# Linear attention: another order in the first pair, and the experts' first tiles prepared beside the last three pairs

### What does this kernel compute?

```python
def _L0_conv_ref(x, w_qkv, w_out, b_out):           # x: (8, 64, 32, 32), 8 heads of 32
    qkv = einsum('bchw,oc->bohw', x, w_qkv).reshape(b, 3, HEADS, DIM, n)
    q, k, v = qkv[:, 0], qkv[:, 1], qkv[:, 2]
    k = softmax(k, axis=-1)                         # over the 1024 positions
    context = einsum('bhdn,bhen->bhde', k, v)
    o = einsum('bhde,bhdn->bhen', context, q).reshape(b, HEADS * DIM, h, w)
    return einsum('bchw,oc->bohw', o, w_out) + b_out[None, :, None, None]

def _L0_ffn_ref(x, Wg, bg, W1, b1, W2, b2):         # 8192 tokens, 64 channels, 8 experts, hidden 256
    top_w, top_i = top_k(xf @ Wg + bg, 2)
    top_w = softmax(top_w)                          # spread to w_dense: (tokens, 8)
    return sum(w_dense[:, e:e+1] * (gelu(xf @ W1[e] + b1[e]) @ W2[e] + b2[e]) for e in range(8))

x = x + _L0_conv_ref(_ln_c(x), ...)
t = to_tokens(x)
t = t + _L0_ffn_ref(_ln_t(t), ...)                  # then three more layers of a mixer and experts
```

### What does the change do?

- First pair: the product for the router and three `fill` products stand between the first keys and the first turn, the second keys ahead of the second turn, and the turn of x ahead of the third turn. VectorE keeps the router ahead of the first turn's copy. The columns of `ident` and `router` in the weights move behind `rank`, so that `fill` reads no column that is written.
- Pair 1 (the second): `on`, `in`, `front` and `center` of tile 0 are issued in it. Pair 2: `square`, `root` (the first part of `invert`), `finish` (its rest) and `back` of tile 0.
- Pair 3 (the last): `copy`, `rank`, `weigh` and `turn` of tile 0, `on`, `in`, `front`, `center` and `root` of tile 1, and three ups. `finish` of tile 1 stands behind its last additions.
- Eight ups instead of six are issued ahead of the first down product, in layer 0 alone. The banks of the early units are other ones.

```diff
--- before.py
+++ after.py
@@ -55,7 +55,7 @@
 def columns():
 
     sizes = [("center", P), ("mean64", P), ("eps5", 1), ("eps6", 1), ("eps10", 1), ("eps11", 1),
-             ("ident", P), ("router", R * E), ("ones64", P), ("m_avg", C), ("pairs", P), ("heads", P), ("rank", E),
+             ("ones64", P), ("m_avg", C), ("pairs", P), ("heads", P), ("rank", E), ("ident", P), ("router", R * E),
              ("l0_wkT", 256), ("l0_wvT", 256), ("l0_wq", 128), ("l0_woT", 128), ("l0_bo", 1),
              ("l1_wT", C), ("l1_b", C)]
     for name, blocks in HIDDEN.items():
...
@@ -165,8 +165,8 @@
         loaded = count("loaded")
         loaded_norm = count("loaded_norm")
         loaded_rest = count("loaded_rest")
-        FIRST, NORM = COLS["L0_bg"][0], COLS["ident"][0]
-        TURN = W[:, NORM:NORM + P + R * E]
+        FIRST, NORM, IDENT = COLS["L0_bg"][0], COLS["ones64"][0], COLS["ident"][0]
+        TURN = W[:, IDENT:IDENT + P + R * E]
         pairs_of = x_dram.rearrange("(q r) c s -> q (r c) s", r=R)
         stored = count("stored")
         ln_centered = count("ln_centered")
...
-        def deep_experts(block, layer, before, renorm=False, out=None, room=0, early=None):
+        def deep_experts(block, layer, before, renorm=False, out=None, room=0, early=None, given=6):
...
-            GIVEN = 6
...
@@ -985,7 +984,7 @@
                     def transpose(p):
                         behind("turn", p - 1)
                         pe.wait_ge(g_split.sem, g_split.at(p + 1))
-                        nc.tensor.transpose(PS[0:G * GW, out_of("turn"), 0:TOK], GATE.rearrange("p a e -> p (a e)"),
+                        nc.tensor.transpose(PS[0:G * GW, out_of("turn", p), 0:TOK], GATE.rearrange("p a e -> p (a e)"),
                                             w("ident")).then_inc(g_turned.sem, 1)
 
                     def prepare(what, p):
...
@@ -1038,7 +1037,7 @@
                     for t in range(NT):
                         for n in range(NBAT):
                             for u in range(t * NB + (n + 1) * BAT, t * NB + (n + 2) * BAT):
-                                if GIVEN <= u < NT * NB:
+                                if given <= u < NT * NB:
                                     up(u)
                             for b in range(n * BAT, (n + 1) * BAT):
                                 down(t, b)
...
@@ -1123,7 +1122,7 @@
                         v.scalar_tensor_tensor(cen, total.unsqueeze(3).to_broadcast([P, HALF, R, C]), -1.0 / C, by_rows,
                                                ALU.mult, ALU.add).then_inc(ln_taken.sem, 1)
 
-                    def invert(p):
+                    def root(p):
                         chain = Chain(dve, ln_newton, p * NEWTON + 2)
                         step = chain.step
                         dve.wait_ge(ln_squared.sem, ln_squared.at(p + 1))
...
@@ -1137,13 +1136,22 @@
                         step(v.tensor_scalar(INV.bitcast(I32), VAR.bitcast(I32), 1, None, ALU.arith_shift_right))
                         step(v.tensor_scalar(INV.bitcast(I32), INV.bitcast(I32), -1, RSQRT_MAGIC,
                                              ALU.mult, ALU.add))
+                        assert chain.n == KINDS + 3, chain.n
+
+                    def finish(p):
+                        chain = Chain(dve, ln_newton, p * NEWTON + 2 + KINDS + 3)
+                        step = chain.step
                         for n in range(3):
                             step(v.tensor_tensor(NEWT, INV, INV, ALU.mult))
                             step(v.scalar_tensor_tensor(NEWT, NEWT, -0.5, VAR, ALU.mult, ALU.mult))
                             step(v.scalar_tensor_tensor(INV, NEWT, 1.5, INV, ALU.add, ALU.mult))
                         v.tensor_tensor(by_image(CEN), by_image(CEN), over_channels(EXPERT_INV), ALU.mult)\
                             .then_inc(ln_scaled.sem, 1)
-                        assert chain.n == NEWTON - 2, chain.n
+                        assert chain.n == NEWTON - 2 - KINDS - 3, chain.n
+
+                    def invert(p):
+                        root(p)
+                        finish(p)
 
                     def rank(p, k):
 
...
@@ -1343,51 +1355,63 @@
 
                 pe.wait_ge(ln_scaled.sem, ln_scaled.at(0))
                 k_of(0, 0)
+                center_router(pe, "L0", 7)
+                fill(6, 3)
                 turn(0, 0)
+                k_of(0, 1)
                 turn(0, 1)
-                center_router(pe, "L0", 7)
-                k_of(0, 1)
+                turn_x(0)
                 for q in range(Q - 1):
                     turn(q, 2)
-                    turn_x(q)
+                    if q:
+                        turn_x(q)
                     turn(q, 3)
+                    if q == 1:
+                        pe.wait_ge(a_xt.sem, a_xt.at(q + 1))
+                        ahead("on", 0)
                     k_of(q + 1, 0)
                     sums(q)
                     turn(q + 1, 0)
+                    if q == 1:
+                        pe.wait_ge(ln_taken.sem, ln_taken.at(1))
                     context(q)
                     turn(q + 1, 1)
                     outward(q)
+                    if q == 1:
+                        ahead("in", 0)
                     k_of(q + 1, 1)
+                    if q == 1:
+                        pe.wait_ge(ln_taken.sem, ln_taken.at(2))
                     joined(q)
+                    if q == Q - 2:
+                        pe.wait_ge(a_pt.sem, a_pt.at((q + 1) * NU + 2))
+                        ahead("back", 0)
                     apply(q)
                 q = Q - 1
+                pe.wait_ge(ln_normed.sem, ln_normed.at(1))
                 turn(q, 2)
                 turn_x(q)
-                pe.wait_ge(a_done.sem, a_done.at(2))
-                ahead("on", 0)
-                ahead("in", 0)
-                turn(q, 3)
-                sums(q)
-                context(q)
-                ahead("back", 0)
-                outward(q)
-                ahead("on", 1)
-                pe.wait_ge(ln_normed.sem, ln_normed.at(1))
-                joined(q)
-                ahead("in", 1)
                 pe.wait_ge(loaded_rest.sem, loaded_rest.at(16))
                 ahead("up", 0)
+                turn(q, 3)
+                ahead("up", 1)
+                pe.wait_ge(a_xt.sem, a_xt.at(q + 1))
+                ahead("on", 1)
+                sums(q)
+                pe.wait_ge(ln_taken.sem, ln_taken.at(3))
+                context(q)
+                outward(q)
+                ahead("in", 1)
+                ahead("turn", 0)
+                pe.wait_ge(ln_taken.sem, ln_taken.at(4))
+                joined(q)
+                pe.wait_ge(g_rows.sem, g_rows.at(1))
+                ahead("up", 2)
                 apply(q)
-                ahead("up", 1)
-                pe.wait_ge(ln_taken.sem, ln_taken.at(4))
-                ahead("up", 2)
-                ahead("up", 3)
+                for u in range(3, 8):
+                    ahead("up", u)
                 pe.wait_ge(a_done.sem, a_done.at(Q * 2))
-                ahead("turn", 0)
-                ahead("up", 4)
-                ahead("up", 5)
                 ahead("back", 1)
-                pe.wait_ge(g_rows.sem, g_rows.at(1))
                 ahead("on", 2)
 
             def scalar(act, ahead):
...
@@ -1399,6 +1423,10 @@
                             act.wait_ge(a_turned.sem, a_turned.at(n - 1))
                         if u == 0 and q > 1:
                             act.wait_ge(a_b1copy.sem, a_b1copy.at(q - 1))
+                        if (q, u) == (2, 2):
+                            ahead("square", 0)
+                        elif (q, u) == (Q - 1, 2):
+                            ahead("copy", 0)
                         b, r = divmod(u, R)
                         nc.scalar.activation(PC[:, u % 2, :], wide(2 * (u % 2)), ACT.Exp, bias=NM[:, u:u + 1],
                                              accum_out=SUM[:, q % 2, r * 2 + b:r * 2 + b + 1])\
...
@@ -1406,19 +1434,17 @@
                     act.wait_ge(a_xturned.sem, a_xturned.at(q + 1))
                     nc.scalar.copy(XT, wide(6).rearrange("p (j r c) -> p j r c", r=R, c=C)).then_inc(a_xt.sem, 1)
                 act.preload_act_table(ACT.Gelu)
-                ahead("square", 0)
-                ahead("copy", 0)
                 act.wait_ge(loaded_rest.sem, loaded_rest.at(16))
                 ahead("up", 0)
                 ahead("up", 1)
                 ahead("bend", 0)
+                ahead("rows", 0)
                 ahead("square", 1)
-                ahead("up", 2)
-                ahead("up", 3)
-                ahead("rows", 0)
-                ahead("up", 4)
-                ahead("up", 5)
+                for u in range(2, 6):
+                    ahead("up", u)
                 ahead("copy", 1)
+                ahead("up", 6)
+                ahead("up", 7)
 
             def vector(dve, ahead):
                 v = nc.vector
...
@@ -1440,24 +1466,27 @@
 
```

(40 more changed lines are left out.)

### What did one profiled run look like?

The page is one execution under the profiler, slowest core; times in us unless marked ns, Lnnn a source line. Parts: engine busy times, 40 slices in busy tenths (PEclk is TensorE's granted clock), DMA queues, the critical chain, the costliest instruction groups (busy, mean ns, idle before and its releaser), DMA issues.

```text
span 1724.8 us, 49636 instructions
## 1 busy us (share of the span) xinstructions
PE 1590.1 (92%) x20700; PEld 720.6 (42%) x20700; DVE 950.3 (55%) x2175; ACT 875.6 (51%) x1198; POOL 522.5 (30%) x692
## 2 busy tenths in 40 slices
PE   6989999999999999898888879899999876999998
PEld 3543333333333333344777763333333432333332
DVE  4675555346674775601666656655452589555542
ACT  4235655655556345543545446555655600555564
POOL 0002322320000456401666662122323254222223
PEclk9999999999999999998999999999999898999999
DMA  6004332400001764276233421332522221232422
GB/s 268 25 7 94 66 83 51 96 29 25 1 1 57 174 159 106 69 288 232 84 122 114 135 88 53 71 78 51 98 52 50 25 24 37 50 69 61 108 56 68
DMA packets 83190, 143.31 MB, mean 83 GB/s; under 512 B 35512, under 2 KB 49976, under 8 KB 81936
## 3 DMA queue, kind: packets, MB, share of 16 engines
q1 hardware_dynamic: 83088, 142.03, 32.0%
HBM read 106.08 MB, written 25.44 MB: 76 GB/s over the span
## 4 chain that ended last, share of the span: by engine, by line
PE 41%; DVE 5%; issue 3%; POOL 1%; ACT 1%; DMA 1%; SPq 0%; POOLq 0%; DVEq 0%; ACTq 0%
PE PS L1031 13%; PE PS L1008 13%; PE PS L2204 5%; PE PS L2184 2%; DVE ARENA L2577 2%; PE PS L2178 1%; PE PS L2197 1%; PE PS L2191 1%; PE PS L2461 1%; PE PS L973 1%; DMA ARENA<-scratch_g 1%; POOL ARENA L2628 1%; DVE ARENA L2591 1%; PE PS L390 1%; PE PS L400 0%
## 5 line engine op out<-in xcount | busy, mean ns | idle before, releaser
L1092 ACT ACTIVATE ARENA<-PS,W 128x1024 f32<-128x1024 f32 x384 | 408.9, 1111 | 316.1 <-PE PS L1031 213.2
L947 POOL TENSOR_TENSOR ARENA<-ARENA 128x512 f32<-128x512 f32 x168 | 213.4, 1270 | 666.9 <-DVE ARENA L1204 666.7
L1008 PE MATMUL PS<-ARENA,W 64*128 64x512 f32 x1536 | 359.9, 606 | 5.7 <-DVE ARENA L1123 2.4
L1031 PE MATMUL PS<-ARENA,W 128*64 128x512 f32 x1536 | 350.8, 598 | 2.6 <-DVE ARENA L1204 2.6
L1204 DVE SCALAR_TENSOR_TENSOR ARENA<-PS,W,ARENA 128x512 f32<-128x512 f32 x192 | 144.1, 751 | 321.3 <-PE PS L1031 284.6
L1008 PEld LDWEIGHTS PS<-ARENA,W 64*128 64x128 f32 x1536 | 140.0, 186 | 170.7 <-issue 101.7
L1031 PEld LDWEIGHTS PS<-ARENA,W 128*64 128x64 f32 x1536 | 101.8, 136 | 240.1 <-issue 231.9
L663 POOL TENSOR_TENSOR ARENA<-ARENA 128x512 f32<-128x512 f32 x56 | 73.8, 1318 | 249.8 <-DVE ARENA L795 247.2
L2204 PE MATMUL PS<-ARENA 32*32 32x32 f32 x8448 | 103.6, 197 | 5.6 <-issue 5.4
L2461 PE MATMUL PS<-ARENA,W 128*128 (+1 forms) x144 | 75.1, 665 | 27.6 <-DVE ARENA L2577 26.2
L2204 PEld LDWEIGHTS PS<-ARENA 32*32 32x32 f32 x8448 | 92.9, 106 | 9.3 <-issue 6.2
(11 more groups left out here) (241 smaller groups left out, 2208.3 us busy)
## 6 DMA issues: line engine op xcount, KB each, us to landing
ARENA<-scratch_g SPq DMA_DIRECT2D x48, 768.0 KB, 12.0
ARENA<-scratch_g SPq DMA_DIRECT2D x80, 256.0 KB, 5.4
ARENA<-scratch_g SPq DMA_DIRECT2D x16, 512.0 KB, 8.4
W<-w_dram SPq DMA_DIRECT2D x1, 7299.5 KB, 21.3
ARENA<-XN SPq DMA_DIRECT2D x12, 512.0 KB, 3.0
ARENA<-XN SPq DMA_DIRECT2D x16, 256.0 KB, 8.7
scratch_x<-ARENA SPq DMA_DIRECT2D x8, 512.0 KB, 4.5
scratch_b<-ARENA SPq DMA_DIRECT2D x8, 512.0 KB, 3.7
```

Source lines behind the costliest of these rows:

```text
L947: nc.gpsimd.tensor_tensor(SUM[:, k, :], SUM[:, k, :], TMP[:, e % 2, :], ALU.add)\
L1008: last = mm(PS[:, (u % UPS) * R + r, :], w(layer + "_w1", b * 128, (b + 1) * 128, half(r)), XS[half(r), t % 2, :], start=True, stop=True)
L1031: last = mm(PS[half(r), out_of(e), :], w(layer + "_w2", b * C, (b + 1) * C), H[:, u % HS, r * T:(r + 1) * T], start=part == 0, stop=part = ...
L1092: f(H[:, u % HS, :], PS[:, at:at + R, :].rearrange("p a b -> p (a b)"), ACT.Gelu, bias=w(layer + "_b1", b, b + 1)).then_inc(e_gelu.sem, 1)
```

### What were the times without the change?

| | |
|---|---|
| median of 3 runs | 1729.26 us (1728.66 to 1731.98) |
| the profiled execution | 1726.56 us, its span 1724.8 us |
| granted TensorE clock, mean | 0.977 |
| TensorE busy | 1590.1 us (92%) |
| VectorE busy | 950.3 us (55%) |
| ScalarE busy | 875.6 us (51%) |
| GpSimd busy | 522.5 us (30%) |

### What did the forecast say?

TensorE was taken to bound the work ahead of the first down product only in part, with waits and a lowered clock. Terms -4 - 6 + 1 - 0.5 = -9.5 us, taken as 9, gave 1720.3 us, range 1715.5 to 1726.0.

### Did it help?

The edit hardly moved the run time (-0.38%).

With the change the kernel takes 1723.21 us (median of 6, 1719.39 to 1724.52), against 1730.12 us (1728.66 to 1731.98) before: a ratio of 0.9962, 95% interval 0.9951 to 0.9972, so 4.8 to 8.5 us less. The profiled execution took 1723.84 us. TensorE is busy 1590.6 us, as before.

What follows compares the result with a forecast made beforehand.

Steps and rivals of the forecast that it cites:

- The first pair, forecast 4 us off: First pair: second keys moved ahead of the second turn start about 34, next pair's keys near 42.5 instead of 46.65.
- The last pair, forecast 6 us off: Last pair with its tail: 21.5 us of full-clock work and 3 us of waits in the 30.56 us.
- the 2.41 us wait ahead of the early ups: Last pair, at 119.48: ends, as tile 1's front, center and gates no longer queue behind the pair's last additions.
- Tile 0, forecast 0.5 us off: First tile: earlier gates may save 0.5 us of its wait; behind it TensorE is full, the rest moves up unchanged.
- Two ups were taken to change only their place: Last pair: two early ups only change their place; no size of their own given.
- The middle pairs, forecast to grow by 1.0 us together: Two middle pairs: idle time takes 1.8 us of turns, but VectorE's finish (2.6 us) precedes a copy with 1.59 us slack.
- The slower way: Last three pairs: VectorE units enter the sums-to-apply chain, 3 us each, first pair's gain lost; slower by over 0.2%: 0.03.
- The sum: Whole change: -4 - 6 + 1 - 0.5 = -9.5 us, taken as 9 for imperfect overlap.

### Why the prediction came out as it did

The first pair is the main cause. With its part alone (second keys ahead of the second turn, turn of x ahead of the third turn, router and fill ahead of the first) the kernel took 1720.98 us against 1728.34, ratio 0.9957 (0.9943 to 0.9970), as much as with the whole change (0.9962, 0.9951 to 0.9972). With all the rest alone it took 1729.70 us, ratio 1.0007 (0.9998 to 1.0016). The products moved in the first pair were not tried one by one, so what each of them brings is not shown.

**The first pair, forecast 4 us off: right, 4.9 us.** The reason given also held: the second keys had stood behind a turn that waited for a copy on VectorE, and the maximum and exponential behind the keys were waited for with an idle TensorE. After the change TensorE turns the second unit and x in that time. The granted clock is 1.00 where it was 0.90, the mean of stretches at 2.4 and at 1.2 GHz. Without the three fill products the pair took 28.65 us, also at 1.00, so neither the gain nor the clock came from them. In that kernel TensorE was busy for 22.79 us of the pair and idle for 5.86, against 25.60 and 8.07 before: the clock gave 2.8 us and the waits 2.2. The clock's part is not certain in every execution. With the changed kernel started 8.2 us later, the same order and waits were followed by products at the lower clock, and the pair took 30.4 us.

**The last pair, forecast 6 us off: 3.5 us, the step that failed.** The forecast put 21.5 us of work at full clock and 3 us of waits into the stretch up to the first down product. It has 23.55 us of busy time and 3.52 us of waits. The waits were nearly right, and the 2.41 us wait ahead of the early ups did end, as forecast. The term that was wrong is the work at full clock: the granted clock was 0.87 there. Behind three waits of 1.62, 0.85 and 0.86 us in the chain, one up took 2.08 instead of 1.13 us and `apply` 2.75 instead of 1.93. With these gaps filled by products that nobody reads (6.7 us), the stretch ran at 1.00 and the same work took about 20.1 us (26.80 - 6.70), so that the lower clock cost some 3 us; but the stretch was no shorter (26.98 for 27.07 us), as the filling took the place of the gain. The three waits have these causes:

- 1.62 us: VectorE's `rank` stands ahead of the copy that frees `context`. The products of `sums` are issued up to 105.2, and the copy starts at 106.32, right behind the last of the 14 operations of `rank`. Before the change this wait was 0.59 us.
- 0.85 us: `outward` waits for VectorE's copies behind `context`. Before the change `back` of tile 0 stood between them and covered 0.66 us, and the wait was 0.28 us. `weigh` has no part in it, as it starts behind these copies (108.32).
- 0.86 us: `joined` waits for `center` of tile 1, which ends at 111.76.

**Tile 0, forecast 0.5 us off: 2.2 us more, the second step that failed.** Behind the first down product TensorE was taken to be full, so that the rest only moves up. The wait for the gates that stood there did end (1.18 us before), but two things came:

- Two ups were taken to change only their place, at no cost, and they were not neutral. `on` of tile 2 starts VectorE's chain for tile 1: `front`, then 14 operations of `rank`, then the first scaling, which frees the bank for `in` of tile 2. The kernel before had ups 6 and 7 behind `on` to cover it; the change moved them ahead of it, and TensorE waited 1.78 us. With these two ups put back behind `on` and all else as changed, the wait was gone and tile 0 ended 2.6 us earlier (153.2 for 155.8), 1.7 us of it by the clock.
- Four ups in tile 0 ran at the lower clock, 5.40 us instead of 3.70. This is no fixed cost of the change. With the rest of the change alone, and with the changed kernel started 8.2 us later, the same waits stood in the last pair and ahead of these ups, and they took 3.70 us. With the first pair's part alone and no fill products they took 5.40 us, with the last pair as it was before.

VectorE after the change, in the last pair and in tile 0:

```profile
106.00 0.17 DVE L1171 TENSOR_TENSOR ARENA<-ARENA 128x8 f32<-128x8 f32 x1
106.32 0.42 DVE L1491 COPY ARENA<-PS 128x256 f32<-128x256 f32 x1 [0.15 <-DVE ARENA L1171]
...
122.81 0.42 DVE L1120 TENSOR_REDUCE ARENA<-PS 128x4 f32<-128x256 f32 x1 [2.41 <-PE PS L972]
...
127.05 0.17 DVE L1171 TENSOR_TENSOR ARENA<-ARENA 128x8 f32<-128x8 f32 x1
127.58 0.75 DVE L1216 SCALAR_TENSOR_TENSOR ARENA<-PS,W,ARENA 128x512 f32<-128x512 f32 x1 [0.36 <-DVE ARENA L1171]
```

L1171 ends `rank`, L1491 is the copy behind `sums`, L1120 begins `front`, L1216 is the first scaling. The chain from 122.81 to 127.58 is nearly all operations of 0.17 to 0.23 us each on 8 to 64 elements. The Trainium skill, page "VectorE: DVE Perf Modes", section on the TRN2 errata, gives a float32 addition of two tensors of N elements (N + 151) / 0.96 ns. An estimate worked out from it is 166 ns for 8 elements and 224 ns for 64, nearly all of it fixed; this trace agrees, with 0.17 and 0.22 to 0.23 us for operations on two tensors of these sizes.

**The middle pairs, forecast to grow by 1.0 us together: 2.9 us.** The mechanism was partly right. Tile 0's turns were to fall into the middle pairs' idle time. They did not, since they stand in TensorE's stream where it was not waiting: busy time rose by 1.15 us in pair 1 (17.73 for 16.58) and by 0.34 in pair 2. `finish` did delay what is behind it, as forecast: `back` waited 1.00 us for it. Not forecast at all was ScalarE: `square` (0.63 us) in pair 1 and `copy` (0.59 us) in pair 2 stand ahead of the third exponential. In pair 1 TensorE's wait for that exponential grew from 0.34 to 0.86 us. After the change, timelines of ScalarE and TensorE:

```profile
74.44 0.63 ACT L1054 ACTIVATE ARENA<-ARENA 128x512 f32<-128x512 f32 x1 [8.58 <-DVE ARENA L1456]
74.98 1.10 ACT L1431 ACTIVATE ARENA<-PS,ARENA 128x1024 f32<-128x1024 f32 x1
```

```profile
76.22 1.09 PE L1301 MATMUL PS<-W,ARENA 128*128 128x128 f32 x8 [0.86 <-ACT ARENA L1431]
...
92.95 0.63 PE L980 MATMUL PS<-W,ARENA 128*128 128x128 f32 x4 [1.00 <-DVE ARENA L1148]
```

**The slower way.** The forecast's way to about 1733 us was that `rank`, `weigh`, `center` and `finish` put themselves into the chain of each of the last three pairs at 3 us each. They did stand in it, at 1.00 us in pair 2 and about 1.9 in the last pair (1.62 for 0.59, and 0.86), and that was too little to outweigh the first pair.

**The sum.** Forecast was 9.5 us up to the end of tile 0, stated as 9; the traces show 3.3 us there (3.8 with an earlier start). The measured 4.8 to 8.5 us lie between. So the forecast time of 1720.3 us was near the measured 1723.21 with its sum wrong by a factor of two and more, and in that it was lucky.

**What stays open** is the 1 to 4.7 us by which the measured gain exceeds the traced 3.8. The profiled execution before (1726.56 us) is itself below the lowest of the six other runs (1728.66), and the stages far behind the change do not last equally long from one execution to the next. The state-space stage from its first to its last segment product, before and after:

```profile
L2178 PE MATMUL PS<-W x64: 376/387/585, 804.2 to 1021.0; 92*128 x64
```

```profile
L2212 PE MATMUL PS<-W x64: 376/387/607, 800.4 to 1019.1; 92*128 x64
```

It took 216.8 us in the one and 218.7 in the other, with the same instructions: the lead of 3.8 us is 1.9 behind it. Over eight traces of this case the stage took 216.8 to 218.7 us, and in seven of them 217.8 or more; only the kernel before is below that. In the other kernels the whole time also departs from the trace, and not always to the same side: with the first pair's part alone tile 0 ended 4.0 us earlier and the whole took 5.2 to 9.9 us less, with the gaps filled it ended 4.4 us earlier and the whole took 2.2 to 5.7 us less. An attempt to tell a fixed saving in the later stages from such scatter, by starting the changed kernel 8.2 us later, gave 1735.40 us against 1728.99: 4.6 us behind at the end of tile 0, and 3.8 to 8.0 us in the whole. That shows no fixed saving, and it does not explain the rest. The Trainium skill, page "TensorE: Matmul & The Clock Gate", section "What's actually happening", says that the activity monitor runs free of the kernel and that one kernel therefore measures a varying number of slow products. The traces agree in so far as the same products behind the same waits ran at full clock in one of these kernels and at the lower one in another (3.70 and 5.40 us). No run here shows that this is what lengthened the stage.

### What carries over to other kernels?

Look first for a product that a slow partner engine needs and that stands behind one which itself waits: moving it one place forward, together with the turn of x and the router's product beside it, gave 4.9 us in a pair of 34, while spreading a dozen units over the rest brought nothing. Idle time of an engine is room for other work only at the very place where its instruction stream waits, and the other engines' parts of that work must not stand ahead of what this one waits for next. Before work is moved out of the way of a chain, ask what it was covering: the two ups moved forward had hidden 1.8 us of VectorE's work on the gates. And where waits are left between products, count their work at the lower clock too: a forecast at full clock throughout left out some 3 us in a pair of 27.

### What did the runs show that I had not expected?

- The clock: three gaps of 1.62, 0.85 and 0.86 to 0.96 us close together were followed by products at up to twice their time (2.08 for 1.13 us) in all four kernels that have them, while a single gap of 2.24 us in the first pair without fill products was followed by a pair at 1.00.
- The clock is not settled by the order of the instructions: four ups behind a wait of 1.78 us took 5.40 us in the changed kernel, and 3.70 us in the same kernel started 8.2 us later. There it was the first pair that ran slow instead (30.4 us for 28.76).
- With the first pair shorter by 4.9 us, the DMA that spreads the gates became what tile 0 waits for: VectorE waited 2.70 us for it, where it had been 1.15, and TensorE 1.62 us behind that. From the first keys to the end of tile 0, 4.4 us were left.
- A fill product of 128x512 float32 costs 0.87 us at full clock (11.32 us for thirteen), since it counts as two matmuls in the trace; seven of them kept the clock up in the last pair, and neither that stretch nor the whole time was shorter for it.
